# Cross attention with its first scores ahead, and four SBUF buffers shared by the five blocks

## The chip, the core and the metric

The kernel runs on one core of a Trainium2 chip. The metric is the time of one execution on the device in microseconds (us), the median of several runs. The core has five engines that run side by side and meet by semaphores: TensorE (PE, matmuls and transposes), VectorE (DVE), ScalarE (ACT), GpSimd (POOL) and SyncE (SP), which here issues nearly all transfers (DMAs) between HBM and the on-chip memory SBUF. Matmul results land in PSUM banks.

## What is computed

`x` is 8 sequences of 512 rows of 512 columns, `ctx_1024` 8 contexts of 77 rows. In the reference's words, shortened:

```python
x = x + cross_attention(layernorm(x), ctx_1024, mask)   # 16 heads of 32
x = x + layers(layernorm(x))                            # two of these:

def _layer(x, wqkv, qs, ksc, wo, lg, lb, w1, b1, w2, b2):
    h = shift_token(x)               # second half of the columns from the row above
    q, k, v = jnp.split(h @ wqkv, 3, axis=-1)            # 8 heads of 64
    q = l2norm(q) * qs
    k = l2norm(k) * ksc
    q, k = rotary_xpos(q, k)
    o = local_attention(q, k, v)     # softmax over the 256 keys up to the query
    x = x + o @ wo
    h = layernorm(shift_token(x)) * lg + lb
    a, g = jnp.split(h @ w1 + b1, 2, axis=-1)            # 1365 columns each
    x = x + (a * jax.nn.gelu(g, approximate=False)) @ w2 + b2
    return x
```

## The kernel before

Five blocks run one after another: cross attention, then for each of two layers local attention and the MLP. Between two blocks all engines meet at a barrier and the block's semaphores are cleared, so a block starts with empty queues. Blocks hand their rows on through HBM: cross attention writes `z0`, local attention reads `z` and writes `y`, the MLP reads `y` and writes the next `z` or adds to the output.

**Order.** Every block goes over the 8 sequences with `over_sequences` (L37): a loop of three turns with two sequences each, then the last two written out. Within a sequence each engine walks through steps `t` up to `LAST_STEP`. At step t it does a fixed set of work (scores of item t, exponentials, transposes of probabilities a few steps later) and whatever the list `ORDER` has at t. Its labels are the filler work of TensorE: `C` transposes the context, `K` and `V` project it, `Th` transposes the normalised rows, `q`, `k`, `v` are projections, `Ti` transposes the softmax's inverse sums, `o` is the output product of 128 rows. A label with a prime belongs to the next sequence, so that its projections are ready when it begins. Numbers are the 128-row or 128-column part. Before the loop, the work in `AHEAD_OF_LOOP` is done for the first sequence. An engine takes its instructions strictly in this order.

**Exactness.** Most matmuls are made of three (`matmul3`, L19 to L21): each operand is a rounded high part and a low part that is the difference. The high part of a weight is a copy with conversion (`w_hi`), the low part a subtraction on VectorE (`w_lo`, L1090 in local attention); the MLP has GpSimd do both, a chunk of 128 hidden columns at a time (L1263 to L1268), while the raw weights stream in.

**Cross attention** (L84 to L598). An item is four heads of 128 query rows, 16 items per sequence. TensorE makes its scores (L373, L375) in one of two banks `s_bank`; VectorE takes the largest per head with its sign turned, `minus_top` (L532); ScalarE makes the exponentials `prob` (L449), which frees the bank; TensorE transposes them and multiplies by `v`. The output product `o3` is the last filler of a sequence. Behind each `o` VectorE adds it to `x` (L522), takes statistics (L524, L526), GpSimd the root (L310, L313), and VectorE makes the normalised row `z` in two halves (L502). GpSimd adds the output bias to the next `x` (L280) once the rows are normalised, and writes the spread-out inverse (L286) that `Ti` transposes.

**Local attention** (L604 to L1105) begins with the load of the first rows (L726), two raw weights (L733), the rotary tables and the scales (L738 to L744). The rows are transposed (L834), rounded (`hT_hi`) and subtracted (`hT_lo`, L1007); q, k, v and their rotation follow. For 128 query rows, `inverse` (L1047) is transposed by `Ti` and copied by ScalarE to `inverseT` (L949); VectorE multiplies the sums by it to `oT` (L1055), and `oT_hi` (ScalarE, L954) and `oT_lo` (VectorE, L1060) feed `o` (L1010 adds it to `z`).

**MLP** (L1112 to L1449) begins with the load of rows and of the rows shifted by one (L1194 to L1198), the first weights (L1208, L1210), small columns (gain, offsets, biases; L1216 to L1224), then the other ten weight chunks, each when GpSimd has converted an earlier one. VectorE takes statistics (L1370 to L1374), GpSimd the root (L1252, L1254), VectorE the normalised `hn` (L1379, L1381), TensorE transposes (L1292), VectorE applies gain and offset (L1393), ScalarE rounds (L1344), VectorE subtracts (`hT_lo`, L1401), and the products `up` begin.

## Time and profile before

| | |
|---|---|
| median of 3 runs | 3602.68 us (3600.68 to 3603.43) |
| the profiled execution | 3606.64 us, its span 3605.0 us |
| mean granted TensorE clock | 0.973 of full |
| TensorE busy | 3390.5 us, 94% of the span |
| VectorE, ScalarE, GpSimd busy | 1670.1, 1265.7, 893.5 us |
| moved by DMA | 137.27 MB, mean 38 GB/s |

Busy time is that of the profiled execution; register, branch and semaphore instructions are not counted in it. Idle time of TensorE is what remains to be read: each waiting instruction carries in square brackets how long its engine stood idle before it and what released it. "issue" there means that nothing the profile shows was waited for. The granted clock is given as PEclk, 1.00 or 0.50, and as a mean where a stretch has both.

### The profile page before, as it was taken

What the parts mean: (1) busy time and instruction counts of PE and PEld (TensorE: products, weight loads), DVE (VectorE), ACT (ScalarE), POOL (GpSimd) and SP (SyncE); (2) the same over time, 40 slices, a digit from 0 to 9 for tenths busy, and PEclk for the clock granted to TensorE, in tenths of its full rate; (3) what the DMA queues carried; (4) which work ended last, traced back from release to release, by engine and by line L of the source; (5) the groups of instructions that cost most, each with busy time, mean ns of one, the idle gap of its engine ahead of it and who ended that gap; (6) DMA issues with size and microseconds to landing.
All of it is one profiled execution on the core that took longest, in us unless ns stands there. A gap on an engine that the chain in (4) does not pass through costs nothing. (4 is left out here: it accounts for less than half of the span.)

```text
span 3605.0 us, 54170 instructions
## 1 busy us (share of the span) xinstructions
PE 3390.5 (94%) x18464; PEld 2578.4 (72%) x18464; DVE 1670.1 (46%) x3634; ACT 1265.7 (35%) x3140; POOL 893.5 (25%) x785
## 2 busy tenths in 40 slices
PE   7988987999999959999999979999999699999998
PEld 5666665777777747777777757777776577777776
DVE  4555555556556544333332255555655433333332
ACT  4445454555555511111111145555554111111111
POOL 2112114444444442000000054444443610000000
PEclk9989998999999979999999989999999799999999
DMA  2111112000000032000000020000000411111100
GB/s 82 53 59 37 49 47 101 25 25 25 25 27 25 13 110 60 30 30 24 18 18 30 12 90 28 25 25 25 25 27 24 125 32 30 30 30 30 29 13 12
DMA packets 105985, 137.27 MB, mean 38 GB/s; under 512 B 21994, under 2 KB 50650, under 8 KB 105708
## 3 DMA queue, kind: packets, MB, share of 16 engines
q1 hardware_dynamic: 101100, 125.29, 10.6%
q0 software_dynamic: 4608, 8.39, 1.5%
q8 instruction: 161, 2.64, 0.3%
q14 instruction: 116, 0.95, 0.1%
HBM read 83.33 MB, written 50.33 MB: 37 GB/s over the span
## 5 line engine op out<-in xcount | busy, mean ns | idle before, releaser
L19 PE MATMUL up_mlp<-hT_hi_mlp,w_hi_mlp 128*128 128x512 f32 (+1 forms) x1408 | 562.6, 400 | 15.1 <-DVE hT_lo_mlp L1401 11.0
L20 PE MATMUL up_mlp<-hT_lo_mlp,w_hi_mlp 128*128 128x512 f32 (+1 forms) x1408 | 560.0, 398 | 0.0
L21 PE MATMUL up_mlp<-hT_hi_mlp,w_lo_mlp 128*128 128x512 f32 (+1 forms) x1408 | 559.7, 397 | 0.0
L1409 DVE SCALAR_TENSOR_TENSOR u_mlp<-up_mlp,b_col_mlp,gelu_mlp 128x512 f32<-128x512 f32 (+1 forms) x176 | 132.1, 751 | 882.2 <-ACT gelu_mlp L1352 882.2
L1352 ACT ACTIVATE gelu_mlp<-up_mlp,b_col_mlp 128x512 f32<-128x512 f32 (+1 forms) x176 | 120.9, 687 | 1023.2 <-PE up_mlp L21 1023.2
L963 ACT ACTIVATE prob_att<-score_att,low_att 128x384 f32<-128x384 f32 (+2 forms) x512 | 273.5, 534 | 240.4 <-DVE low_att L1033 189.1
L1033 DVE CUSTOM_DVE_ANT_0 score_att<-s_bank_att,mask_att,rnorm_att 128x384 f32<-128x384 f32 (+2 forms) x512 | 247.1, 514 | 237.8 <-PE s_bank_att L875 176.1
L19 PE MATMUL gen_att<-w_hi_att,hT_hi_att 128*128 128x512 f32 x768 | 320.3, 417 | 13.6 <-issue 9.7
L19 PEld LDWEIGHTS up_mlp<-hT_hi_mlp,w_hi_mlp 128*128 128x128 f32 (+1 forms) x1408 | 261.9, 186 | 91.5 <-DVE hT_lo_mlp L1401 14.5
L21 PEld LDWEIGHTS up_mlp<-hT_hi_mlp,w_lo_mlp 128*128 128x128 f32 (+1 forms) x1408 | 261.7, 186 | 69.6
L20 PEld LDWEIGHTS up_mlp<-hT_lo_mlp,w_hi_mlp 128*128 128x128 f32 (+1 forms) x1408 | 262.1, 186 | 67.1
L21 PE MATMUL gen_att<-w_hi_att,hT_lo_att 128*128 128x512 f32 x768 | 305.1, 397 | 1.5 <-issue 1.5
L20 PE MATMUL gen_att<-w_lo_att,hT_hi_att 128*128 128x512 f32 x768 | 305.5, 398 | 0.0
L791 POOL TENSOR_TENSOR rot_cos_att<-raw_att,tab_att 128x512 f32<-128x512 f32 x128 | 168.5, 1316 | 547.9 <-ACT raw_att L941 547.8
L19 PE MATMUL acc_mlp<-w_hi_mlp,u_hi_mlp 128*128 128x512 f32 (+1 forms) x704 | 281.8, 400 | 4.3 <-DVE u_lo_mlp L1413 4.3
L20 PE MATMUL acc_mlp<-w_lo_mlp,u_hi_mlp 128*128 128x512 f32 (+1 forms) x704 | 279.2, 397 | 0.0
L21 PE MATMUL acc_mlp<-w_hi_mlp,u_lo_mlp 128*128 128x512 f32 (+1 forms) x704 | 277.7, 394 | 0.0
L875 PE MATMUL s_bank_att<-kT_att,qT_att 64*128 64x384 f32 (+2 forms) x1024 | 201.6, 455 | 8.5 <-issue 2.7
L882 PE MATMUL t_bank_att<-ident,prob_att 128*128 128x128 f32 x1152 | 202.9, 286 | 0.4 <-ACT prob_att L963 0.4
L899 PEld LDWEIGHTS o_bank_att<-probT_att,v_att 128*64 128x64 f32 x2304 | 120.6, 136 | 105.4 <-issue 69.9
L797 POOL TENSOR_TENSOR turned_att<-rot_cos_att,rot_sin_att 128x512 f32<-128x512 f32 x128 | 168.4, 1315 | 102.6 <-DVE rot_sin_att L1024 101.0
L803 POOL TENSOR_TENSOR rnorm_att<-sumsq_att,minus_half 128x16 f32<-128x16 f32 x64 | 187.2, 2925 | 5.3
(154 smaller groups left out, 5948.1 us busy)
## 6 DMA issues: line engine op xcount, KB each, us to landing
z_att<-z SPq DMA_DIRECT2D x16, 1024.0 KB, 5.7
y<-z_att SPq DMA_DIRECT2D x64, 256.0 KB, 2.0
y_mlp<-y SPq DMA_DIRECT2D x16, 1024.0 KB
w_raw_mlp<-in_L_ffn_w_dram SPq DMA_DIRECT2D x60, 256.0 KB, 3.7
x_cross<-in_x_dram SPq DMA_DIRECT2D x8, 1024.0 KB, 5.6
out_dram<-x_cross SPq DMA_DIRECT2D x32, 256.0 KB, 2.0
z<-z_cross SPq DMA_DIRECT2D x32, 256.0 KB, 2.1
z<-y_mlp SPq DMA_DIRECT2D x32, 256.0 KB, 2.2
```

The source lines that it names most:

```text
L19: pe.matmul(out, lhs_hi, rhs_hi, start=first, stop=False)
L20: pe.matmul(out, lhs_hi, rhs_lo, start=False, stop=False)
L21: return pe.matmul(out, lhs_lo, rhs_hi, start=False, stop=last)
L791: pool.tensor_tensor(rot_cos[:, m, :].rearrange("p (h d) -> p h d", d=DH), raw[:, m, :].rearrange("p (h d) -> p h d", d=DH), tab[:, 2 * m, ...
L797: pool.tensor_tensor(turned[:, j % 2, m, :], rot_cos[:, m, :], rot_sin[:, m, :], ALU.add)\
L803: pool.tensor_tensor(rnorm[:, j, :], sumsq[:, j % 2, :], minus_half[:, :], ALU.pow).then_inc(rnorm_done, 1)
L875: pe.matmul(s_bank[i % 2][:, 0:N], qT[rows, h // 2, q * P:(q + 1) * P], kT[rows, h // 2, (q + 1) * P - N:(q + 1) * P], start=True, stop=Tr ...
L882: mm = pe.transpose(t_bank[i % 2][:, b * P:(b + 1) * P], prob[:, i % 4, b * P:(b + 1) * P], ident[:, :])
L963: act.activation(prob[:, i % 4, 0:N], score[:, i % 4, 0:N], ACT.Exp, bias=low[:, i % 4:i % 4 + 1], scale=-1.0, accum_out=total[:, q % 2, h ...
L1033: dve.tensor_tensor_reduce(score[:, i % 4, 0:N], s_bank[i % 2][:, 0:N], mask[:, KEYS - N:KEYS], rnorm[:, q, h:h + 1], 3e38, ALU.add, ALU.m ...
L1352: act.activation(gelu[0:r, :], bank[pair_of(p, place(c, after == 0)) + 1][0:r, :], ACT.Gelu, bias=b1_col[0:r, 1, c:c + 1]).then_inc(gelu_d ...
L1409: dve.scalar_tensor_tensor(out=u[0:r, :], in0=bank[pair_of(p, place(c, last))][0:r, :], scalar=b1_col[0:r, 0, c:c + 1], in1=gelu[0:r, :], ...
```

## The change

Four SBUF buffers are made once and handed to all blocks: `stage` (raw weights), `rows` (the first of the two row buffers), `rows_prev` (shifted rows) and `normal` (normalised rows; in local attention also `turned`). In a block's last sequence SyncE first issues the loads of the next block's first rows and first raw weights into them: for local attention the raw q and k weights, for the MLP the shifted rows and chunks 0 and 1. The next block counts its semaphores up instead of loading.

In its last sequence local attention takes the statistics of the MLP's first rows (VectorE, steps 21 to 27), GpSimd makes the root, and VectorE normalises them (steps 33 to 39). The MLP leaves out its own for sequence 0. At its start GpSimd makes `w_hi` of q, and TensorE waits for one more memset, behind it. `inverse`, `inverseT` and `oT` of local attention have one buffer instead of two, with waits to match.

In cross attention the scores and `minus_top` of items 0 and 1 of the next sequence are made at step 26 of the current one, `ORDER` and the step tables are set anew.

```diff
+def rows_of_first_sequence(sp, shared, rows_dram, landed):
+    sp.dma_start(shared["rows"][:, :, :], rows_dram[0, :, :].rearrange("(j p) d -> p j d", p=P)).then_inc(landed, 16)
...
+def qk_weights(sp, shared, wqkv, layer, landed):
+    K, D = wqkv.shape[1] // P, wqkv.shape[1]
+    raw = shared["stage"][:, :].rearrange("p (m k n) -> p m k n", m=2, k=K)
+    for m in range(2):
+        sp.dma_start(raw[:, m, :, :], wqkv[layer, :, m * D:(m + 1) * D].rearrange("(k p) n -> p k n", p=P)).then_inc(landed, 16)
...
+def mlp_weights(sp, shared, w1, w2, layer, c, r, landed):
+    K, HID, D = w1.shape[1] // P, w2.shape[1], w2.shape[2]
+    w1_raw, w2_raw = mlp_raw_weights(shared, K, D)
+    for side in range(2):
+        at = side * HID + c * P
+        sp.dma_start(w1_raw[:, c % 2, :, side, 0:r],
+                     w1[layer, :, at:at + r].rearrange("(k p) m -> p k m", p=P)).then_inc(landed, 16)
+    sp.dma_start(w2_raw[0:r, c % 2, :], w2[layer, c * P:c * P + r, :]).then_inc(landed, 16)
...
+def shifted_rows(sp, shared, y_dram, n, landed):
+    H = y_dram.shape[2] // 2
+    S, J, D = y_dram.shape[1], y_dram.shape[1] // P, y_dram.shape[2]
+    sp.dma_start(shared["rows_prev"][1:P, 0, :], y_dram[bass.ds(n, 1), 0:P - 1, H:D].rearrange("a p d -> p (a d)"))\
+      .then_inc(landed, 16)
+    sp.dma_start(shared["rows_prev"][:, 1:J, :],
+                 y_dram[bass.ds(n, 1), P - 1:S - 1, H:D].rearrange("a (j p) d -> p (a j) d", p=P)).then_inc(landed, 16)
...
-    ORDER = [(1, "C0'"), (1, "C1'"), (3, "K0'"), (5, "V0'"), (9, "Th0'"), (10, "Th1'"),
-             (10, "Ti0"), (12, "Th2'"), (13, "Th3'"), (14, "Ti1"), (15, "q0'"), (17, "o0"), (18, "Ti2"),
-             (19, "q1'"), (20, "q2'"), (21, "o1"), (22, "Ti3"), (24, "q3'"), (25, "o2"), (27, "o3")]
+    ORDER = [(1, "C0'"), (1, "C1'"), (3, "K0'"), (5, "V0'"), (9, "Th0'"), (9, "Ti0"), (10, "Th1'"),
+             (10, "Th2'"), (12, "Ti1"), (13, "Th3'"), (14, "o0"), (16, "q0'"), (17, "Ti2"), (19, "q1'"),
+             (19, "Ti3"), (20, "q2'"), (23, "o1"), (23, "o2"), (25, "q3'"), (29, "o3")]
...
+    FIRST_PAIR_STEP = 26
+    STATS_STEP = 4
+    NORMALISE_STEP = 7
+    INVERT_STEP = {6: 0, 10: 1, 14: 2, 18: 3}
+    SCALE_STEP = {10: 0, 15: 1, 19: 2, 23: 3}
+    SPLIT_STEP = {12: 0, 17: 1, 20: 2, 22: 3}
+    RESULT_STEP = {19: 0, 23: 1, 25: 2, 29: 3}
...
+            def load_for_next_block():
+                for j in range(J):
+                    sp.wait_ge(z_stored[j], 32)
+                sp.wait_ge(w_lo_done, 2)
+                rows_of_first_sequence(sp, shared, z_dram, ahead_in)
+                qk_weights(sp, shared, wqkv, 0, ahead_in)
             def step(n, p, after):
+                if after == 0:
+                    load_for_next_block()
...
-                pe.wait_ge(neg_done, n + 1)
                 for t in range(LAST_STEP + 1):
-                    if t < ITEMS:
+                    if 2 <= t < ITEMS:
                         scores(n, p, t)
+                    if t == FIRST_PAIR_STEP and after:
+                        pe.wait_ge(neg_done, n + 2)
+                        scores(n + 1, 1 - p, 0)
+                        scores(n + 1, 1 - p, 1)
...
+            scores(0, 0, 0)
+            scores(0, 0, 1)
...
-                    if t < ITEMS:
+                    if 2 <= t < ITEMS:
                         minus_tops(n, t)
+                    if t == FIRST_PAIR_STEP and after:
+                        minus_tops(n + 1, 0)
+                        minus_tops(n + 1, 1)
...
+            minus_tops(0, 0)
+            minus_tops(0, 1)
...
+    STATS_AHEAD, NORMALISE_AHEAD = {21: 0, 23: 1, 25: 2, 27: 3}, {33: 0, 35: 1, 37: 2, 39: 3}
...
+        z = [shared["rows"], sb("z", [P, J, D])]
...
+        turned = shared["normal"][:, :, :].rearrange("p (j m) d -> p j m d", j=2)
...
+        total, reciprocal, inverse = sb("total", [P, 2, HEADS]), sb("reciprocal", [P, 2, HEADS]), sb("inverse", [P, D])
+        inverseT, oT = sb("inverseT", [P, D]), sb("oT", [P, D])
...
-            load(0, 0)
-            weights(0)
-            weights(1)
+            sp.sem_inc(z_in[0], 16)
+            for m in range(2):
+                sp.sem_inc(w_in[m], 16)
...
+            def load_for_next_block():
+                sp.wait_ge(stored[0], 16 * J * NS // 2)
+                rows_of_first_sequence(sp, shared, y_dram, rows_ahead)
+                shifted_rows(sp, shared, y_dram, 0, rows_ahead)
+                sp.wait_ge(w_lo_done, 4)
+                for c in range(2):
+                    mlp_weights(sp, shared, w1, w2, layer, c, P, weights_ahead)
...
+            pool.tensor_scalar(w_hi[:, 0, :, :], w_raw[:, 0, :, :], 1.0, 0.0, ALU.mult, ALU.add).then_inc(w_q_hi_done, 1)
+            pool.memset(rows_prev[0:1, 0, :], 0.0).then_inc(edge_zero, 1)
...
+                    pool.wait_ge(moments_done, J)
+                    pool.tensor_tensor(rstd[:, :], moments[:, :, 1], consts["eps"][:, 0:J], ALU.add).then_inc(var_done, 1)
+                    pool.wait_ge(var_done, 1)
+                    pool.tensor_tensor(rstd[:, :], rstd[:, :], minus_half[:, 0:J], ALU.pow).then_inc(rstd_done, 1)
...
-            pe.wait_ge(edge_zero, 2)
+            pe.wait_ge(edge_zero, 3)
...
-                    act.wait_ge(oT_done, n * J + (j + 1))
-                    act.activation(inverseT[:, j % 2, :], src[:, :], ACT.Copy).then_inc(gen_free[g % 2], 1)
+                    act.wait_ge(oT_done, n * J + (j + 2))
+                    act.activation(inverseT[:, :], src[:, :], ACT.Copy).then_inc(gen_free[g % 2], 1)
...
-                    high_part(0)
...
+            def stats_for_next_block(j):
+                H = D // 2
+                dve.wait_ge(rows_ahead, 3 * 16)
+                dve.bn_stats(stats[:, j, 0, :], shared["rows"][:, j, 0:H]).then_inc(stats_done, 1)
+                dve.bn_stats(stats[:, j, 1, :], rows_prev[:, j, :]).then_inc(stats_done, 1)
+                dve.wait_ge(stats_done, 2 * j + 2)
+                dve.bn_aggr(moments[:, j, :], stats[:, j, :, :].rearrange("p a b -> p (a b)")).then_inc(moments_done, 1)
...
+            def normalise_for_next_block(j):
+                H = D // 2
+                dve.wait_ge(rstd_done, 1)
+                dve.tensor_scalar(next_normal[:, j, 0:H], shared["rows"][:, j, 0:H], moments[:, j, 0:1], rstd[:, j:j + 1],
+                                  ALU.subtract, ALU.mult)
...
-                dve.wait_ge(oT_lo_done, n * J + (q + 1))
-                dve.tensor_tensor(oT[:, q % 2, :], o_bank[q % 2][:, :], inverseT[:, q % 2, :], ALU.mult).then_inc(oT_done, 1)
+                dve.wait_ge(oT_lo_done, n * J + (q + 2))
+                dve.tensor_tensor(oT[:, :], o_bank[q % 2][:, :], inverseT[:, :], ALU.mult).then_inc(oT_done, 1)
...
+                    if t in STATS_AHEAD and after == 0:
+                        stats_for_next_block(STATS_AHEAD[t])
+                    if t in NORMALISE_AHEAD and after == 0:
+                        normalise_for_next_block(NORMALISE_AHEAD[t])
...
+                    dve.wait_ge(w_q_hi_done, 1)
...
+            sp.sem_inc(y_in[0], 3 * 16)
+            for c in range(2):
+                sp.sem_inc(w_in[c], 3 * 16)
...
-                    sp.wait_ge(hn_done, J)
...
+            def load_for_next_block():
+                sp.wait_ge(stored[0], 16 * J * NS // 2)
+                rows_of_first_sequence(sp, shared, z_dram, ahead_in)
+                sp.wait_ge(hT_lo_done, NS * K)
+                qk_weights(sp, shared, wqkv, layer + 1, ahead_in)
             def step(n, p, after):
+                if after == 0 and not accumulate:
+                    load_for_next_block()
...
-            root(0)
+            pool.sem_inc(var_done, 1)
+            pool.sem_inc(rstd_done, 1)
...
-            norm_stats(0, 0)
-            normalise(0, 0)
+            dve.sem_inc(stats_done, 2 * J)
+            dve.sem_inc(moments_done, J)
+            dve.sem_inc(hn_done, J)
```

The last sequence of the MLP block of layer 0 asks for the next layer's rows and weights in the same way.

**TensorE, cross attention, from one sequence to the next.** Before (`gen` banks hold filler results; the first row is the last matmul of o3, `c_rows` is the next context):

```order
L21 MATMUL gen1_cross<-w_hi_cross,oT_lo_cross 128x512
...
L373 MATMUL s_bank0_cross<-k_diag_cross,qT_cross 128x308
L375 MATMUL s_bank0_cross<-neg_cross,first_row_cross 128x308
...
L373 MATMUL s_bank1_cross<-k_diag_cross,qT_cross 128x308
L375 MATMUL s_bank1_cross<-neg_cross,first_row_cross 128x308
...
L334 MATMUL gen0_cross<-ident,c_rows_cross 128x77 x2
L334 MATMUL gen1_cross<-ident,c_rows_cross 128x77 x2
```

Afterwards (the scores on top stand between q3' and o3; the first `L19` row begins o3):

```order
L429 MATMUL s_bank0_cross<-k_diag_cross,qT_cross 128x308
L431 MATMUL s_bank0_cross<-neg_cross,first_row_cross 128x308
...
L429 MATMUL s_bank1_cross<-k_diag_cross,qT_cross 128x308
L431 MATMUL s_bank1_cross<-neg_cross,first_row_cross 128x308
...
L19 MATMUL gen1_cross<-w_hi_cross,oT_hi_cross 128x512
...
L390 MATMUL gen0_cross<-ident,c_rows_cross 128x77 x2
L390 MATMUL gen1_cross<-ident,c_rows_cross 128x77 x2
...
L429 MATMUL s_bank0_cross<-k_diag_cross,qT_cross 128x308
L431 MATMUL s_bank0_cross<-neg_cross,first_row_cross 128x308
...
L438 MATMUL t_bank0_cross<-ident,prob_cross 77x128 x4
...
L397 MATMUL gen0_cross<-cT_cross,w_kv_cross 128x77 x16
```

The first pair of scores moved ahead of o3; behind it now stand the context's transposes, items 2 and 3, transposes of `prob` and K0' (the `w_kv` row).

**VectorE, the end of the last sequence of local attention in layer 0.** Before:

```order
L1060 TENSOR_TENSOR oT_lo_att0<-oT_att0,oT_hi_att0 128x512
L1045 RECIPROCAL reciprocal_att0<-total_att0 128x8
L1047 COPY inverse_att0<-reciprocal_att0 128x512
L1040 COPY probT_att0<-t_bank1_att0 128x384
L1055 TENSOR_TENSOR oT_att0<-o_bank1_att0,inverseT_att0 128x512
L1060 TENSOR_TENSOR oT_lo_att0<-oT_att0,oT_hi_att0 128x512
L1010 TENSOR_TENSOR z_att0<-gen0_att0,z_att0 128x512
L1010 TENSOR_TENSOR z_att0<-gen1_att0,z_att0 128x512
```

Afterwards:

```order
L1167 TENSOR_TENSOR oT_lo_att0<-oT_att0,oT_hi_att0 128x512
L1144 TENSOR_SCALAR normal_shared<-rows_shared,moments_att0,rstd_att0 128x256
L1146 TENSOR_SCALAR normal_shared<-rows_prev_shared,moments_att0,rstd_att0 128x256
L1152 RECIPROCAL reciprocal_att0<-total_att0 128x8
L1154 COPY inverse_att0<-reciprocal_att0 128x512
...
L1144 TENSOR_SCALAR normal_shared<-rows_shared,moments_att0,rstd_att0 128x256
...
L1162 TENSOR_TENSOR oT_att0<-o_bank1_att0,inverseT_att0 128x512
L1144 TENSOR_SCALAR normal_shared<-rows_shared,moments_att0,rstd_att0 128x256
L1146 TENSOR_SCALAR normal_shared<-rows_prev_shared,moments_att0,rstd_att0 128x256
L1167 TENSOR_TENSOR oT_lo_att0<-oT_att0,oT_hi_att0 128x512
L1099 TENSOR_TENSOR z_att0<-gen0_att0,z_att0 128x512
L1099 TENSOR_TENSOR z_att0<-gen1_att0,z_att0 128x512
```

Four pairs of `normal_shared` instructions are new: one ahead of the last reciprocal, two (one shown by its first row) ahead of the last `oT`, one between it and its `oT_lo`.

**GpSimd, the start of local attention in layer 0.** Before:

```order
L764 MEMSET hT_hi_att0 128x4
L765 MEMSET hT_lo_att0 128x4
L768 MEMSET mask_att0 128x384
L771 AFFINE_SELECT mask_att0<-mask_att0 128x128
...
L778 TENSOR_TENSOR tab_att0<-tab_att0,scales_att0 128x256 x4
```

Afterwards:

```order
L847 TENSOR_SCALAR w_hi_att0<-stage_shared 128x2048
L848 MEMSET rows_prev_shared 1x256
L849 MEMSET hT_hi_att0 128x4
L850 MEMSET hT_lo_att0 128x4
L853 MEMSET mask_att0 128x384
...
L863 TENSOR_TENSOR tab_att0<-tab_att0,scales_att0 128x256 x4
```

The conversion of the whole q weight stands ahead of the three memsets now.

## Rows read from the trace of the kernel before

**Rows 1.** The page, part 1 (busy us) and 6 (DMA, us to landing).

```profile
PE 3390.5 (94%) x18464; PEld 2578.4 (72%) x18464; DVE 1670.1 (46%) x3634; ACT 1265.7 (35%) x3140; POOL 893.5 (25%) x785
...
y<-z_att SPq DMA_DIRECT2D x64, 256.0 KB, 2.0
```

**Rows 2.** TensorE's waits, grouped: line, releaser: us, times, longest.

```profile
PE up_mlp L1292 <- DVE hn_mlp L1381: 59.8, 8, 22.2
PE s_bank_cross L373 <- ACT prob_cross L449: 43.1, 33, 6.8
PE gen_att L834 <- DMA z_att<-z: 25.3, 2, 12.7
...
PE up_mlp L19 <- DVE hT_lo_mlp L1401: 11.0, 4, 4.5
```

**Rows 3.** By stretch: us, each engine's busy us, PEclk, DMA share, GB/s.

```profile
50.10:113.30 63.20, 60.47 (x422) 44.07 (x422) 36.02 (x78) 32.41 (x98) 10.85 (x16) 1.00 0.07 25
...
252.00:318.70 66.70, 64.52 (x412) 48.09 (x412) 35.22 (x76) 31.32 (x94) 10.83 (x16) 0.90 0.10 39
...
457.40:520.30 62.90, 60.60 (x408) 44.52 (x408) 34.84 (x76) 31.30 (x94) 10.84 (x16) 0.96 0.11 39
```

**Rows 4.** Timeline of TensorE, sequence begins: start, us, op [idle before <- releaser].

```profile
116.99 0.79 PE L373 MATMUL s_bank_cross<-k_diag_cross,qT_cross 128*128 128x308 f32 x2 [3.70 <-ACT prob_cross L449]
...
325.50 0.88 PE L373 MATMUL s_bank_cross<-k_diag_cross,qT_cross 128*128 128x308 f32 x1 [6.78 <-ACT prob_cross L449]
```

**Rows 5.** Timeline of VectorE, at the change of sequence and at the loop's turn.

```profile
246.82 0.69 DVE L522 TENSOR_TENSOR x_cross<-gen_cross,x_cross 128x512 f32<-128x512 f32 x1 [1.04 <-PE gen_cross L21]
...
250.45 0.84 DVE L532 TENSOR_REDUCE minus_top_cross<-s_bank_cross 128x4 f32<-128x308 f32 x2
...
323.88 0.86 DVE L532 TENSOR_REDUCE minus_top_cross<-s_bank_cross 128x4 f32<-128x308 f32 x2 [2.98 <-issue]
```

**Rows 6.** Timelines at the start of local attention: SyncE, TensorE, VectorE.

```profile
572.32 0.40 SPq L726 DMA_DIRECT2D z_att<-z  x1
...
578.04 1.94 PE L834 MATMUL gen_att<-ident,z_att 128*128 128x128 f32 x8 [12.60 <-DMA z_att<-z]
...
585.05 4.49 DVE L1090 TENSOR_TENSOR w_lo_att<-w_raw_att,w_hi_att 128x2048 fp32r<-128x2048 f32 x2 [1.04 <-ACT w_hi_att L987]
...
587.44 0.77 PE L19 MATMUL gen_att<-w_hi_att,hT_hi_att 128*128 128x512 f32 x1 [4.86 <-issue]
...
603.18 0.47 PE L19 MATMUL gen_att<-w_hi_att,hT_hi_att 128*128 128x512 f32 x1 [1.95 <-DVE w_lo_att L1090]
```

**Rows 7.** Timelines at the start of the MLP: SyncE, TensorE, VectorE, GpSimd.

```profile
1277.38 0.41 SPq L1194 DMA_DIRECT2D y_mlp<-y  x1
...
1286.34 0.44 SPq L1216 DMA_DIRECT2D g_col_mlp<-in_L_ffn_ln_g_dram  x1
...
1292.40 0.35 SPq L1224 DMA_DIRECT2D b_row_mlp<-in_L_ffn_b_dram  x1
...
1295.46 2.34 POOL L1266 TENSOR_TENSOR w_lo_mlp<-w_raw_mlp,w_hi_mlp 128x1024 fp32r<-128x1024 f32 x1
...
1311.58 5.16 DVE L1401 TENSOR_TENSOR hT_lo_mlp<-hn_mlp,hT_hi_mlp 128x512 fp32r<-128x512 f32 x3 [0.69 <-ACT hT_hi_mlp L1344]
...
1312.33 0.79 PE L19 MATMUL up_mlp<-hT_hi_mlp,w_hi_mlp 128*128 128x512 f32 x1 [4.51 <-DVE hT_lo_mlp L1401]
```

**Rows 8.** Busy time by stretch: near local attention's end, and the MLP's start.

```profile
1244.30:1257.70 13.40, 13.40 (x116) 9.04 (x114) 9.89 (x29) 9.65 (x27) 0.00 (x0) 1.00 0.06 21
...
1275.40:1319.80 44.40, 10.75 (x29) 7.27 (x30) 22.86 (x28) 2.19 (x4) 23.35 (x19) 0.50 0.65 180
```

**Rows 9.** Instructions on one tile, 1500 to 2070 us: ns min/median/max.

```profile
L1379 DVE TENSOR_SCALAR hn_mlp<-y_mlp,moments_mlp,rstd_mlp x20: 406/407/409, 1556.7 to 1940.3; 128x256 f32<-128x256 f32 x20
```

**Rows 10.** Timelines inside local attention: VectorE's product, ScalarE's next copy.

```profile
928.04 0.69 DVE L1055 TENSOR_TENSOR oT_att<-o_bank_att,inverseT_att 128x512 f32<-128x512 f32 x1 [0.38 <-issue]
...
940.20 0.59 ACT L949 ACTIVATE inverseT_att<-gen_att 128x512 f32<-128x512 f32 x1
```

113 lines of the change are left out of this document (59 added, 54 removed).

## The prediction, made before the changed kernel was run

> **What bounds the kernel now.** I read the page's part 1 first. TensorE is busy 3390.5 of 3605.0 us [rows 1], so the kernel ends when TensorE has done its matmuls, and what the change can win is TensorE's idle time (214.5 us) and the time for which its clock is at the lower of its two levels, 1.2 instead of 2.4 GHz. Next I read TensorE's waits by cause [rows 2]. Four causes hold 139 us. MLP: 59.8 us before the first transposes wait for VectorE's normalised rows, and 11.0 us before the first `up` products wait for `hT_lo`. Local attention: 25.3 us before the first transposes wait for the load of `z`. Each of these three is paid at the start of two blocks (the 8 and 4 waits of the MLP lines are 4 and 2 per block). Cross attention: 43.1 us wait for `prob`. Of these, 32.4 us lie at the seven changes of sequence: five of 3.7 to 3.9 us, of which the first is shown, and two of 6.8 us, of which the second is shown [rows 4]. The other 10 us are waits of 0.2 to 0.6 us. Other engines have room wherever TensorE is full: late in local attention VectorE works 9.89 of 13.40 us and GpSimd not at all [rows 8].
>
> **Cross attention, the change of sequence.** Before, the first scores of a sequence stand behind o3, the last product of the sequence ahead. Their bank is freed by an exponential, and that needs VectorE's `minus_top`, which stands behind the whole end of o3: sum, statistics, two normalisations. It runs from 246.82 to 250.45, that is 3.63 us [rows 5], and TensorE waits 3.70 [rows 4]. From `minus_top` at 323.88 to TensorE at 325.50 are 1.62 more, so the whole chain is 5.25. Afterwards two items of scores and their `minus_top` are done ahead of o3, and behind o3 TensorE first has both context transposes, scores 2 and 3, four `prob` transposes and K0', 28 matmuls, before it wants the bank that the late chain frees. At the mean of 60.47 / 422 = 0.14 us [rows 3] they are 4.0 us; K0' and the scores work on full fp32 and are longer than that (a score pair is 0.79 [rows 4]), and I take 5.7. The chain fits under it, so five waits go whole: 5 x 3.75 = 18.8. At the two turns of the loop VectorE stands still for a further 2.98 us with nothing to wait for [rows 5]. The change does not take this away, and 5.25 + 2.98 is 2.5 over the cover, which I leave at each of the two: 2 x (6.8 - 2.5) = 8.6. Sum 27.4.
>
> The clock comes on top. Where TensorE has waited, its clock is at 1.2 GHz for a while. The first sequence, with no wait ahead of it, runs 422 matmuls in 63.2 us at full clock; 412 at its pace are 61.7. The stretch behind one 3.7 us wait took 66.7 at 0.90, 5.0 more, and a later one 62.9 at 0.96, 1.2 more [rows 3]. With the waits gone I take 5.0 once and 1.2 at five more, 11.0, less 0.4 for the waits that stay. **Cross: -38.** Bounds: if the five short waits go with half a microsecond of clock each and nothing is won at the turns, it is -21. With the turns hidden too (5 more) and half of the 10 us of small waits gone by the new order of the fillers it is -(38 + 5 + 5) = -48.
>
> Moves with no cost: normalising one step earlier and `Ti1` two steps earlier. GpSimd's bias addition stands ahead of what `Ti1` reads and starts one step earlier with the normalisation; a wait there would be a small one in each sequence, which the bounds of cross take in.
>
> **Local attention, its start, twice.** Before: block begins at 572.32 with the load, transposes start at 578.04, 5.7 us later [rows 6]. Afterwards the rows lie in SBUF when the block begins, but TensorE waits until GpSimd has written `w_hi` of q (128x2048) and three memsets. The nearest row is a subtraction of two operands on VectorE, 4.49 us for two of this size [rows 6], thus 2.2 each; I take 1.9 for a one-operand GpSimd copy and 0.5 for memsets and start: transposes at +2.5. Gain 3.3. If GpSimd needs twice as long, it is 1.4; the memsets stand behind the copy, so its whole length is paid. From transposes to q0 TensorE idles 4.86 us, in which VectorE makes two parts `w_lo` after ScalarE's `w_hi` [rows 6]. Of two ScalarE copies one is left in this chain and the q part starts earlier: 1.0. The wait of 1.95 at 603.18 for `w_lo` of v, behind the table work, shrinks by 0.8, since the table and the scales are asked for with less in front of them. **-5.1 each, two blocks -10** (bounds 2 and 8 each). The second block's start costs the same by the grouped waits, 25.3 for two [rows 2].
>
> **MLP, its start, twice.** Before: block begins at 1277.38, `up` begins at 1312.33 and stops once more, 1.1 us; the group holds 11.0 us = 2 x 4.51 and two such stops [rows 2, 7]. That is 36.1 us from the start of the block. Afterwards rows, shifted rows, the weights of chunks 0 and 1 and the normalised rows lie there. Left is: TensorE's transposes, which can start at once; then VectorE's `L1393`, which needs the gain and bias columns. These are small loads issued from 1286.34 to 1292.75, 6.4 us for all of them [rows 7]; then the last needs some 2.0 us to land, as a store of 256 KB does [rows 1]: +8.4. At 0.44 us for each of seven issues, as the first of them takes, it is +5.1. I take +7.8, near the first, since the slow issues of the trace are of these loads themselves. The wait of 4.51 between the last transpose and `up` [rows 7] holds `L1393`, ScalarE's copy and the first `L1401`; I take 4.4, and 0.4 more for GpSimd's conversions beside it: `up` at +12.6. The weights are no bound: chunk 0 is converted in four pieces of at most 2.34 us [rows 7], 9.4 at the very most. Gain 36.1 - 12.6 = 23.5.
>
> What it costs: the last sequence of local attention has VectorE make 8 statistics and 8 half-row normalisations more. One takes 0.41 us [rows 9], so 6.6 us over the whole sequence, where VectorE has 3.5 free of 13.4 [rows 8]. The four pairs stand between the last products: one between `oT` and `oT_lo`, ahead of o3, where ScalarE's split leaves VectorE 0.7 idle. I count 0.6 us at the end and 0.9 for the statistics, 1.5 in all (0 to 3). GpSimd has nothing else there. **-22 and, for the second, which starts alike, -21: together -43** (bounds 16 and 26 each). At its start the clock is at the lower level throughout (0.50 over 44 us [rows 8]), before and after, so nothing else is won.
>
> VectorE's `L1401`, three in 5.16 us [rows 7], runs beside GpSimd's conversions, and the same holds of `L1379`, 0.41 us alone [rows 9]. The Trainium skill has the cause in "SBUF — State Buffer", section "Who interferes with whom": a VectorE instruction with two SBUF inputs contends with a GpSimd instruction that reads SBUF, and whoever issues second is blocked for the whole instruction. By that rule the first `hT_lo` can meet a 2.34 us conversion whole, and each MLP start would be up to 2.3 later than I say. The trace agrees that such work is slower in company.
>
> **The sum.** 38 + 10 + 43 = 91 us off. The profiled execution took 3606.6 (span 3605.0 and 1.6 around it), 3.9 above the median of 3602.7. 3606.6 - 91 = 3515.6; from the median 3511.7. I say **3512**.
>
> The Trainium skill, "Advanced Engine Details and Errata", section "Control Flow Timing", puts a compare-and-branch at about 108 ns. The trace shows 2.98 us of VectorE at the turn. By the page the residual of 2 x 2.5 at the turns would vanish and the sum be 96; the measurement decides.
>
> **Rivals.**
> (1) The change of sequence still waits on VectorE. If the exponential of item 2 comes 2 us later than I think, because VectorE first ends o3, five waits stay at about 2 and the clock falls all the same. Cross then gives 24 instead of 38: 3526. For it: the margin is only about 0.5 us by the lengths in the trace. Against: the chain of 3.63 us and `minus_top` are all that VectorE has.
> (2) The MLP starts later than +12.6, on its small loads or on GpSimd's hold of VectorE: 7 or 8 us more each, 3527. For it: slow issues in the trace, up to 4 us for one load.
> (3) The loads ahead bring nothing, since the clock or a first use (constants, ready counts) holds the blocks up as before, so that only cross gains: 3565.
> (4) Slower. `inverse`, `inverseT` and `oT` in local attention lose their second buffer. 64 query tiles pass through them (four of each of 8 sequences, two layers). ScalarE may copy the next `inverseT` only when VectorE's product has read the last. In the trace the product runs at 928.04 and the next copy at 940.20, 11.5 us of slack [rows 10]. Each tile would have to cost TensorE 91 / 64 = 1.4 us to consume the gain, and 2 us each give 3512 + 128 = 3640. It decides from where the copy comes within the chain product, split, subtraction (2.5 us); the slack speaks against it.
>
> **How the numbers follow.** Forecast 0.61 (3512; its terms' bounds, 116 and 57 us off, give 3487 to 3546), rival 1 0.19, rival 2 0.11, rival 3 0.04, rival 4 0.05. Rivals 1 and 2 lie inside the forecast's bounds. All at their bounds with 5 us for the spread of runs: the range is 3482 to 3552; outside it are rivals 3 and 4 and some of both together. 0.2% is 7 us, about what a measurement of this kernel tells from no change. Faster by more than that: all but rival 4 and a mix of rivals 3 and 4, 0.94. Within: 0.02. Slower: 0.04.
>
> **What would show it.** Cross: TensorE's waits for `prob` fall from 43.1 to about 15 us, and its seven changes show nothing but two of 2 to 3 us. Local attention: transposes 2 to 3 us behind the start of the block instead of 5.7, and released by GpSimd's memset. MLP: the 59.8 us line is gone; the first `up` stands 11 to 15 us behind the block's start, after a wait on VectorE. The clock at the MLP start stays at 0.50 for a shorter time. Wrong it would be if a new line of TensorE's waits on `inverseT` or `Ti` in local attention, or on GpSimd's bias addition in cross attention, came to over 10 us, or if VectorE's last sequence of local attention ran over by more than 3 us.

## The result, and the profile after

The changed kernel takes 3506.8 us (median of 4 runs, 3502.8 to 3509.6), the kernel before 3603.05 (median of 4); the ratio is 0.9733, 95% interval 0.9716 to 0.975. Predicted were 3512. The profiled execution has a span of 3507.9 us, 97.1 less than before.

The page, parts 1 and 2, after: busy time by engine, and the granted clock in 40 slices.

```profile
PE 3376.0 (96%) x18464; PEld 2571.9 (73%) x18464; DVE 1654.8 (47%) x3634; ACT 1260.4 (36%) x3138; POOL 907.2 (26%) x787
...
PEclk9999999999999999999999999999999999999999
```

No slice has a mean clock under 0.9 of full speed any more. TensorE is busy 14.5 us less for the same 18464 matmuls [rows 1], and idle 82.6 us less. The busy time is less mainly by the clock; the experiments e1 and e2 show a part that is not. Its waits after, grouped as in [rows 2]:

```profile
PE gen_att L924 <- POOL hT_lo_att L850: 18.3, 2, 9.5
PE up_mlp L19 <- DVE hT_lo_mlp L1515: 17.3, 4, 7.8
PE s_bank_cross L429 <- ACT prob_cross L511: 15.6, 22, 2.9
...
PE up_mlp L1406 <- DVEq L1556: 8.8, 2, 4.4
PE gen_att L19 <- issue: 8.7, 4, 3.7
...
PE gen_cross L390 <- DVE x_cross L584: 3.2, 5, 0.7
```

The line of 59.8 us is gone; its place has 8.8 us that are the change of block alone. The wait for `prob` fell from 43.1 to 15.6. The start of local attention fell from 25.3 to 18.3 and is now released by a memset of GpSimd. One line grew: the first `up` products wait 17.3 us for `hT_lo` instead of 11.0, since the wait there now holds all that is left of the MLP's start.

By blocks, each from the last matmul of the block ahead to its own last (us, from the timelines):

| | cross | local 0 | MLP 0 | local 1 | MLP 1 |
|---|---|---|---|---|---|
| before | 565.4 | 708.1 | 805.2 | 708.0 | 805.5 |
| after | 522.4 | 703.0 | 783.8 | 701.7 | 783.7 |
| predicted gain | 38 | 5.1 | 22 | 5.1 | 21 |
| gain | 43.0 | 5.1 | 21.4 | 6.3 | 21.8 |

The predicted 22 and 21 of the MLP hold 1.5 of work that is paid in local attention. Put where they are paid, 3.6 were forecast for each local block and 23.5 and 22.5 for the MLP blocks. Single traces scatter: with the same MLP code, the traces of e1, e2, e3 and e5 below have MLP blocks of 780.3 to 781.8 us.

**Cross attention.** The timeline of TensorE at the first change of sequence and at the first turn of the loop, after (before: [rows 4]):

```profile
111.14 0.35 PE L390 MATMUL gen_cross<-ident,c_rows_cross 77*128 77x77 f32 x2 [0.65 <-DVE x_cross L584]
...
111.59 0.79 PE L429 MATMUL s_bank_cross<-k_diag_cross,qT_cross 128*128 128x308 f32 x2
...
174.72 1.01 PE L429 MATMUL s_bank_cross<-k_diag_cross,qT_cross 128*128 128x308 f32 x2 [2.92 <-ACT prob_cross L511]
```

The five ordinary changes have no wait over 0.7 us; what is there is a transpose of the context that waits for VectorE to read the o2 or o3 bank. At the two turns 2.92 us are left, where I had left 2.5. But the engine is another one than I named. ScalarE at the same two places:

```profile
110.57 1.84 ACT L511 ACTIVATE prob_cross<-s_bank_cross,minus_top_cross 128x77 f32<-128x77 f32 x8 [3.59 <-PE gen_cross L390]
...
173.70 1.84 ACT L511 ACTIVATE prob_cross<-s_bank_cross,minus_top_cross 128x77 f32<-128x77 f32 x8 [6.41 <-issue]
```

At an ordinary change it makes the exponentials of items 0 and 1 right behind the context's transposes; at the turn it stands idle for 6.41 us instead of 3.59 with nothing to wait for in the end, and they come 3 us late. VectorE had made both `minus_top` by 168.38 and is not in this chain:

```profile
167.90 0.48 DVE L594 TENSOR_REDUCE minus_top_cross<-s_bank_cross 128x4 f32<-128x308 f32 x1 [0.16 <-PE s_bank_cross L431]
```

**The start of local attention**, after (before: [rows 6]), GpSimd and TensorE:

```profile
529.62 1.90 POOL L847 TENSOR_SCALAR w_hi_att<-stage_shared 128x2048 fp32r<-128x2048 f32 x1 [3.94 <-POOLq L174]
```

```profile
531.90 1.97 PE L924 MATMUL gen_att<-ident,rows_shared 128*128 128x128 f32 x8 [9.52 <-POOL hT_lo_att L850]
...
540.20 0.77 PE L19 MATMUL gen_att<-w_hi_att,hT_hi_att 128*128 128x512 f32 x1 [3.73 <-issue]
...
553.61 0.47 PE L19 MATMUL gen_att<-w_hi_att,hT_hi_att 128*128 128x512 f32 x1 [0.40 <-DVE w_lo_att L1204]
```

The conversion of the q weight takes 1.90 us, as estimated. The transposes stand 2.3 us behind the block's start instead of 5.7, the q product waits 3.73 instead of 4.86, and the `w_lo` of v costs 0.40 instead of 1.95.

**The start of the MLP**, after (before: [rows 7]), SyncE, TensorE and VectorE:

```profile
1229.92 0.39 SPq L1322 DMA_DIRECT2D g_col_mlp<-in_L_ffn_ln_g_dram  x1
...
1233.30 0.35 SPq L1330 DMA_DIRECT2D b_row_mlp<-in_L_ffn_b_dram  x1
```

```profile
1229.83 2.38 PE L1406 MATMUL up_mlp<-ident,normal_shared 128*128 128x128 f32 x10 [4.41 <-DVEq L1556]
...
1241.24 0.79 PE L19 MATMUL up_mlp<-hT_hi_mlp,w_hi_mlp 128*128 128x512 f32 x1 [7.79 <-DVE hT_lo_mlp L1515]
```

```profile
1236.55 2.97 DVE L1507 TENSOR_SCALAR normal_shared<-up_mlp,g_col_mlp,b_col_mlp 128x512 f32<-128x512 f32 x4 [10.40 <-DMA b_row_mlp<-in_L_ffn_b_dram]
...
1240.21 6.20 DVE L1515 TENSOR_TENSOR hT_lo_mlp<-normal_shared,hT_hi_mlp 128x512 fp32r<-128x512 f32 x4 [0.69 <-ACT hT_hi_mlp L1458]
```

TensorE begins with its 16 transposes at once and is through in 3.6 us. VectorE starts when the last of the seven small loads has landed, 6.7 us behind the block's start (predicted 7.8; the seven issues take 3.7 us instead of 6.4, and the last load lands 2.9 us behind its issue, where 2.0 had been taken), and `up` begins at +11.4, with one more stop of 0.85, thus +12.3 (predicted 12.6). The change of block itself takes 4.41 us between matmuls, where 3.9 lay before between the last matmul and the block's first load, and TensorE's clock stays at its lower level longer behind `up`:

```profile
1241.20:1250.40 9.20, 8.30 (x18) 5.81 (x19) 5.21 (x3) 0.54 (x2) 8.96 (x7) 0.50 0.80 247
```

At 0.50 for 9.2 us from the first `up`; before it was 7.5 us (to the end of the stretch in [rows 8], 1319.8).

### The profile page after: what moved, and what is told of

The parts are those of the page before. It is cut to its first block and busy times, and to the rows that moved or that the text cites. A ratio compares the mean times of both kernels' runs of the same rounds, so it can differ in the third digit from the quotient of the medians.

```text
span 3507.9 us, 54143 instructions
## 1 busy us (share of the span) xinstructions
PE 3376.0 (96%) x18464; PEld 2571.9 (73%) x18464; DVE 1654.8 (47%) x3634; ACT 1260.4 (36%) x3138; POOL 907.2 (26%) x787
## 5 line engine op out<-in xcount | busy, mean ns | idle before, releaser
L19 PE MATMUL up_mlp<-hT_hi_mlp,w_hi_mlp 128*128 128x512 f32 (+1 forms) x1408 | 564.2, 401 | 21.4 <-DVE hT_lo_mlp L1515 17.3
L19 PEld LDWEIGHTS up_mlp<-hT_hi_mlp,w_hi_mlp 128*128 128x128 f32 (+1 forms) x1408 | 262.7, 187 | 97.7 <-DVE hT_lo_mlp L1515 20.4
L19 PE MATMUL gen_att<-w_hi_att,hT_hi_att 128*128 128x512 f32 x768 | 320.5, 417 | 9.5 <-issue 8.7
L19 PE MATMUL acc_mlp<-w_hi_mlp,u_hi_mlp 128*128 128x512 f32 (+1 forms) x704 | 281.9, 400 | 4.3 <-DVE u_lo_mlp L1527 4.3
L882 POOL TENSOR_TENSOR normal_shared<-rot_cos_att,rot_sin_att 128x512 f32<-128x512 f32 x128 | 171.0, 1336 | 102.6 <-DVE rot_sin_att L1113 101.0
L1527 DVE TENSOR_TENSOR u_lo_mlp<-u_mlp,u_hi_mlp 128x512 fp32r<-128x512 f32 (+1 forms) x176 | 128.3, 729 | 133.3 <-ACT u_hi_mlp L1471 133.3
```

The costliest lines, as they stand in the source:

```text
L19: pe.matmul(out, lhs_hi, rhs_hi, start=first, stop=False)
L882: pool.tensor_tensor(turned[:, j % 2, m, :], rot_cos[:, m, :], rot_sin[:, m, :], ALU.add)\
L1527: dve.tensor_tensor(u_lo[0:r, b, :], u[0:r, :], u_hi[0:r, b, :].bitcast(FP32), ALU.subtract)\
```

## The experiments

All edits are on the changed kernel unless said otherwise; times are medians, with the ratio to the kernel before.

### The parts: e1, e2, e3

e1 puts cross attention back as it was, tables and scores:

```diff
-                    if t == FIRST_PAIR_STEP and after:
-                        pe.wait_ge(neg_done, n + 2)
-                        scores(n + 1, 1 - p, 0)
-                        scores(n + 1, 1 - p, 1)
...
-    ORDER = [(1, "C0'"), (1, "C1'"), (3, "K0'"), (5, "V0'"), (9, "Th0'"), (9, "Ti0"), (10, "Th1'"),
...
+    ORDER = [(1, "C0'"), (1, "C1'"), (3, "K0'"), (5, "V0'"), (9, "Th0'"), (10, "Th1'"),
...
```

> The changed kernel with cross attention's order, steps and scores as before; the loads ahead, the shared buffers and the local and MLP blocks as changed. Theory A (the parts add up: cross gave 43 us, the starts of the four later blocks 54): 3550 us, TensorE's waits for prob back at 43 us, cross attention 565 us long, the other blocks as in the changed kernel. Rival B (part of the gain is shared, for example because the loads for the next block run beside the rotated last sequence only without harm): the sum does not hold and the time is under 3540 or over 3560.

Measured: 3548.5 us (3544.9 to 3550.2), ratio 0.985 (0.9834 to 0.9867). Cross attention is 565.6 us long, its wait for `prob` 42.1 us. So 41.7 us of the gain are cross attention's, against the 43.0 read from the block lengths, and 54.6 are left for the four starts.

e2 takes the first half of that diff alone (no rotation, new `ORDER` and step tables); e3 the second half alone (rotation, old `ORDER` and step tables).

> The changed kernel, but scores and minus_top of items 0 and 1 are made at the start of their own sequence again; the new order of fillers and the new steps stay. Theory A (what gains is that the first scores no longer stand behind o3's chain): the seven waits at the changes of sequence return, 3.7 us five times and 6.8 twice, with the lower clock behind them, 3545 to 3552 us. Rival B (the new order of the fillers carries a good part of cross attention's gain): 3520 to 3535.

> The changed kernel with the first scores still made at step 26 of the sequence ahead, but the order of fillers and the steps of normalising, scaling, splitting and storing as before. Theory A (rotation is what gains, the order is trimming): 3507 to 3514 us, no wait over 1 us at the changes but for the two turns of the loop. Rival B (without the new order the pair's minus_top stands behind o2's sum and statistics on VectorE, and o3 at step 27 leaves too short a cover, so waits of 1 to 2 us come back at each change, and the lower clock with them): 3520 to 3535.

Measured: e2 3528.7 (3524.2 to 3537.6), ratio 0.9806; e3 3531.0 (3528.2 to 3538.8), ratio 0.9808. Both times rival B. Cross attention is 544.4 us in e2 and 548.1 in e3, against 565.6 with neither and 522.4 with both. So the new order of fillers is worth about as much as the rotation, 21 and 18 us each alone. Whether having both gives 4 to 5 us more is not shown: the same cross attention code took 565.4 us in the trace of the kernel before and 560.5 in that of e8 below, by its clock.

What the order does stands in the stretches between the waits at the changes. The first two full sequences (422 and 412 matmuls) of e1, and then of e2; columns as in [rows 3]:

```profile
51.14:114.30 63.16, 60.47 (x422) 44.06 (x422) 36.03 (x78) 32.32 (x98) 10.83 (x16) 1.00 0.07 25
118.00:180.23 62.23, 60.14 (x412) 44.38 (x412) 35.08 (x76) 31.30 (x94) 10.79 (x16) 0.97 0.12 42
```

```profile
50.60:112.08 61.48, 59.69 (x422) 44.29 (x422) 36.63 (x79) 32.16 (x98) 10.91 (x16) 1.00 0.08 29
115.54:175.84 60.30, 59.12 (x412) 43.92 (x412) 35.64 (x78) 31.16 (x94) 11.12 (x16) 0.97 0.14 49
```

A sequence is 1.7 and 1.9 us shorter at the same clock, by 0.9 us less idle time and 0.8 to 1.0 us less busy time: 14 us over eight. The waits at the ordinary changes were also 3.5 to 3.6 instead of 3.7 to 3.9 us, and the mean clock of the block was 0.97 instead of 0.96, which is most of the rest. That the same matmuls at the same clock are busy 0.8 us less I can't explain.

What rotation lacks without the new order is a wait that it opens itself. The first row is TensorE, the second VectorE in e3:

```profile
130.35 1.39 PE L426 MATMUL s_bank_cross<-k_diag_cross,qT_cross 128*128 128x308 f32 x2 [2.53 <-ACT prob_cross L508]
```

```profile
126.01 2.47 DVE L546 BATCH_NORM_STATS2 stats_cross<-x_cross 128x6 f32<-128x512 f32 x4 [2.67 <-DMA x_cross<-in_x_dram]
```

With the change of sequence closed, the statistics of the next rows at step 4 come before the load of `x` has landed; VectorE waits 2.67 us, and `minus_top` stands behind it. Three of the five ordinary changes in e3 are followed by such a wait, 2.5 to 2.9 us of TensorE each. In the changed kernel the same instruction waits at most 0.59, and in e1 it does not wait. It was not foreseen, neither in the sum nor in rival 1.

### The turns of the loop: e4, e11

e4 writes the eight sequences of cross attention out; e11 those of all blocks, together with the edits of e5 and e6.

```diff
+def every_sequence(eng, count, step):
+    for n in range(count):
+        step(n, n % 2, min(count - 1 - n, 2))
```

> The changed kernel with cross attention's eight sequences written out, with no loop. Theory A (the two waits of 2.9 us that are left lie at the turns of the loop and come from VectorE's idle 3 us there; the two stretches at the lower clock after them, 3.4 and 6.8 us, follow from them): both waits go, 3497 to 3501 us. Rival B (the longer code costs in fetching what the turns cost, at places that this trace does not show): 3505 or more.

Measured: 3512.6 us (3511.1 to 3515.4), ratio 0.9755 (0.9739 to 0.9771): about 6 us slower than the changed kernel, and rival B's range. And yet cross attention is 512.7 us instead of 522.4, as theory A had it: the two waits of 2.9 are gone, and the lower clock that followed. (The engine that came late at the turns was ScalarE, not VectorE as the expectation says.) What was won was lost in blocks whose source was not touched: MLP 0 took 790.2 instead of 783.8, local 1 712.0 instead of 701.7. TensorE, at turns of their loops:

```profile
1428.15 0.79 PE L21 MATMUL up_mlp<-hT_hi_mlp,w_lo_mlp 128*128 128x512 f32 x1 [1.92 <-issue]
...
2218.04 0.79 PE L971 MATMUL s_bank_att<-kT_att,qT_att 64*128 64x128 f32 x2 [2.41 <-issue]
```

It waits for nothing that the trace shows, in the middle of a group of matmuls. In the trace of the changed kernel no wait on issue at these turns is over 1.1 us. The source of these blocks is the same, so where their code lies is one thing that differs. That it is the cause is not shown: turns of local attention's loop in layer 1 cost about 2 us in other traces too, in the kernel before, where nothing had moved, and in e3:

```profile
2466.31 0.73 PE L875 MATMUL s_bank_att<-kT_att,qT_att 64*128 64x128 f32 x4 [1.98 <-issue]
```

```profile
2244.50 0.60 PE L962 MATMUL s_bank_att<-kT_att,qT_att 64*128 64x128 f32 x4 [1.92 <-issue]
```

Only the waits of 1.9 us at both turns of MLP 0, within the first group of `up`, are e4's alone.

> As the run with both edits, with all five blocks' eight sequences written out, so that no loop is left. With cross attention alone written out, cross attention became 9.7 us shorter, while the loops of three later blocks came to lose 1.4 to 3 us at turns where they had lost about 1. Theory A (that loss comes from where the loop's code lies when it is fetched anew at a turn; with no turn it is gone everywhere): 3480 to 3490 us, no wait on issue over 0.5 us after a block's first product. Rival B (long straight code must be fetched all the time and stalls at places of its own): 3500 or more.

Measured: 3478.8 us (3478.1 to 3480.2), ratio 0.9661 (0.9646 to 0.9676), 18.4 below its looped twin e9 and 1.2 below theory A's range. Behind the first products of the blocks TensorE has no wait on issue over 0.8 us; theory A had said 0.5. Cross attention is 512.0 us long, the MLP blocks 775.6 each (e9: 777.9 and 778.7). The page, part 3, counts the packets of instruction code (queue: packets, MB, share); the changed kernel, and then e11:

```profile
q8 instruction: 179, 2.93, 0.3%
q14 instruction: 117, 0.96, 0.1%
```

```profile
q8 instruction: 151, 2.47, 0.3%
q14 instruction: 86, 0.70, 0.1%
```

With every loop written out the program is longer, and yet less code is fetched. If a loop kept its code over a turn, the looped kernel would fetch less; so it fetches it anew.

### The starts: e5, e6, e7

```diff
e5
-            pool.tensor_scalar(w_hi[:, 0, :, :], w_raw[:, 0, :, :], 1.0, 0.0, ALU.mult, ALU.add).then_inc(w_q_hi_done, 1)
             pool.memset(rows_prev[0:1, 0, :], 0.0).then_inc(edge_zero, 1)
             pool.memset(hT_hi[:, :, 0:1].bitcast(FP32), 0.0).then_inc(edge_zero, 1)
             pool.memset(hT_lo[:, :, 0:1].bitcast(FP32), 0.0).then_inc(edge_zero, 1)
+            pool.tensor_scalar(w_hi[:, 0, :, :], w_raw[:, 0, :, :], 1.0, 0.0, ALU.mult, ALU.add).then_inc(w_q_hi_done, 1)
e6
-            dve.wait_ge(small_in, SMALL)
+            dve.wait_ge(columns_in, 32)
             transposed(0, 0, 0, 0, hT_first)
             transposed_lo(0, hT_first)
+            dve.wait_ge(small_in, SMALL - 32)
...
```

(e6 also gives these two loads the semaphore `columns_in`; e7 lets the MLP block take statistics and normalise its first rows itself, with the loads still ahead.)

> The changed kernel, but at the start of local attention GpSimd makes its three memsets first and the conversion of the whole q weight behind them. Theory A (the transposes wait 2.1 us for the memsets only because the conversion stands ahead of them, and the q product waits for the transposed rows and the low part of the weight behind them): transposes 0.4 us after the block's start, the q product 1.8 us earlier in both blocks, 3503 us in all. Rival B (the q product is held by the q weight's parts, not by the rows): transposes earlier, the q product where it was, 3506 to 3507.

Measured: 3500.2 us (3498.3 to 3502.5), ratio 0.972. TensorE:

```profile
533.50 1.94 PE L924 MATMUL gen_att<-ident,rows_shared 128*128 128x128 f32 x8 [7.83 <-POOL hT_lo_att L849]
...
541.77 0.77 PE L19 MATMUL gen_att<-w_hi_att,hT_hi_att 128*128 128x512 f32 x1 [3.73 <-issue]
```

The block starts at 532.86: transposes at +0.6, the q product at +8.9 instead of +10.6, 1.7 us, theory A. The time fell by 6.6, more than 2 x 1.7 and more than theory A's 3503. The rest is in MLP blocks that were not edited and take 780.7 and 780.6 here, 783.8 and 783.7 in the trace of the changed kernel; cross attention, not edited either, takes 3.3 more, 525.7. In the changed kernel the lower clock at the MLP's start comes in two pieces and here in one, and there a turn of each MLP loop, with a wait of 1.1 or 1.2 us on issue, has 3.4 us at 0.50 with it, which e5 has not. Runs of one kernel differ by such amounts (3502.8 to 3509.6), and differences of 3 us between two times say little.

> The changed kernel, but at the start of the MLP VectorE waits only for the gain and offset columns (two of the seven small loads, with a semaphore of their own) before it applies them. Theory A (the start is now held by the last of the seven small loads, which lands 6.7 us after the block's start; the transposes are through at 3.7 us and the two columns by 4.5): up begins 2 us earlier in both blocks, 3502 to 3503 us. Rival B (VectorE then runs its four products beside GpSimd's longest conversion and is held by it, so that what the loads give back is lost): under 0.7 us each, 3505.5 to 3507.

Measured: 3500.6 us (3499.3 to 3504.0), ratio 0.9724. VectorE, GpSimd and TensorE:

```profile
1233.67 2.97 DVE L1507 TENSOR_SCALAR normal_shared<-up_mlp,g_col_mlp,b_col_mlp 128x512 f32<-128x512 f32 x4 [7.46 <-PE up_mlp L1406]
...
1237.33 6.72 DVE L1515 TENSOR_TENSOR hT_lo_mlp<-normal_shared,hT_hi_mlp 128x512 fp32r<-128x512 f32 x4 [0.70 <-ACT hT_hi_mlp L1458]
```

```profile
1237.02 2.35 POOL L1380 TENSOR_TENSOR w_lo_mlp<-stage_shared,w_hi_mlp 128x1024 fp32r<-128x1024 f32 x1
```

```profile
1239.97 0.80 PE L19 MATMUL up_mlp<-hT_hi_mlp,w_hi_mlp 128*128 128x512 f32 x1 [6.41 <-DVE hT_lo_mlp L1515]
```

VectorE begins 2.9 us earlier than in the changed kernel, `up` only 1.3 (10.1 us behind the block's start instead of 11.4). The first `hT_lo` was issued 0.3 us behind the start of GpSimd's subtraction of 2.35 us, and `up` begins 0.6 us after that ended: between theory A and rival B, and rival B's mechanism. The time, 3500.6, is below the ranges of both; as in e5, that is more than two starts give, and single times of one kernel scatter by as much.

> The changed kernel with the loads for the MLP still made ahead, but statistics, root and normalising done by the MLP block itself at its start, as before; local attention's last sequence is free of them. Theory A (normalising ahead is worth more than the loads: at the block's start it takes 15.5 us beside GpSimd's conversions, of which the transposes' 3.6 can hide under none): the MLP starts 10 to 14 us later in both blocks, local attention ends 1.5 us sooner, 3525 to 3532 us. Rival B (the loads gave nearly all, and normalising would fit before the small loads land at 6.7 us): 3507 to 3512.

Measured: 3526.3 us (3524.7 to 3531.5), ratio 0.9795, theory A. TensorE:

```profile
1233.87 0.48 PE L1398 MATMUL up_mlp<-ident,normal_shared 128*128 128x128 f32 x1 [10.70 <-DVE normal_shared L1487]
...
1250.60 0.79 PE L19 MATMUL up_mlp<-hT_hi_mlp,w_hi_mlp 128*128 128x512 f32 x1 [4.51 <-DVE hT_lo_mlp L1507]
```

The block starts at 1227.4. With the later stop of 1.1 us `up` runs from +24.3, where it was +36.1 before and is +12.3 in the changed kernel. So of what an MLP start gained, one half is the loads (11.8 us) and one half normalising ahead (12.0). The local blocks are 701.5 and 700.9 us without the additional work on VectorE, 703.0 and 701.7 with it: it costs about 1 us.

### One buffer: e8

The kernel before with one buffer for `inverse`, `inverseT` and `oT`:

```diff
-                    act.wait_ge(oT_done, n * J + (j + 1))
-                    act.activation(inverseT[:, j % 2, :], src[:, :], ACT.Copy).then_inc(gen_free[g % 2], 1)
+                    act.wait_ge(oT_done, n * J + (j + 2))
+                    act.activation(inverseT[:, :], src[:, :], ACT.Copy).then_inc(gen_free[g % 2], 1)
...
```

> The kernel before, with inverse, inverseT and oT of local attention in one buffer each instead of two, and nothing else changed. Theory A (10 us of slack between a product and the next copy: no cost): 3602 to 3604 us, no wait of TensorE on Ti over 0.5 us. Rival B (64 query tiles pass through them; where the last products of a sequence lie close together the copy comes late): 0.3 us each, 3620.

Measured: 3602.9 us (3600.5 to 3608.9), ratio 1.0007 (0.9998 to 1.0017). Theory A; rival 4 of the prediction falls.

### Towards a faster one: e9, e10, e12

e9 is e5 and e6 together. e10 adds:

```diff
             for c in range(C):
+                if c == 1:
+                    pool.wait_ge(hT_lo_done, K)
```

> The two edits of the runs with the memsets first and with the columns first together, on the changed kernel. Theory A (they lie in different blocks and add: 1.7 us each in the two local blocks, 1.3 us each in the two MLP blocks, 6 us against the changed kernel by the traces, up to 12 by the single times, which hold chance in the clock too): 3497 to 3501 us. Rival B (one of the two single times was good luck of the clock, and together they give no more than one): 3501 to 3504.

> As the run with both edits, and in the MLP GpSimd begins its conversion of weight chunk 1 only when VectorE has made the four hT_lo of the first sequence. Theory A (in the run with the columns first VectorE's first product came 2.9 us earlier, but up only 1.3: the first hT_lo met GpSimd's 2.35 us conversion and was held for its whole length; with that gone hT_lo takes 0.7 us each): up 1.6 to 2 us earlier again in both blocks, 3494 to 3498 us, the four hT_lo in 2.8 us instead of 6 to 7. Rival B (chunk 1 now comes too late for the second up, or the pipeline of chunks slips for good): TensorE waits for w_ready by some us in both blocks, 3500 to 3515.

Measured, both within theory A: e9 3497.2 us (3494.5 to 3498.8), ratio 0.9709; e10 3495.7 us (3491.2 to 3498.8), ratio 0.9706. VectorE, and then TensorE, in e10:

```profile
1235.70 2.50 DVE L1517 TENSOR_TENSOR hT_lo_mlp<-normal_shared,hT_hi_mlp 128x512 fp32r<-128x512 f32 x4 [0.70 <-ACT hT_hi_mlp L1460]
```

```profile
1236.44 0.79 PE L19 MATMUL up_mlp<-hT_hi_mlp,w_hi_mlp 128*128 128x512 f32 x1 [4.51 <-DVE hT_lo_mlp L1517]
...
2209.18 0.60 PE L965 MATMUL s_bank_att<-kT_att,qT_att 64*128 64x128 f32 x4 [2.03 <-issue]
```

The four `hT_lo` take 2.50 us instead of 6.89 in e9, and `up` begins 8.2 us behind the block's start instead of 10.1: the mechanism is as theory A says. The total moved by 1.6 only, in times that scatter by more (e10: 3491.2 to 3498.8). In the traces the MLP blocks are 2.0 and 1.4 us shorter. The turn of local attention's loop with 2.03 us (the second row), and the next with 2.07, took nothing of the gain: e9 has waits of 2.00 and 2.35 us at the same two turns, the first here.

```profile
2210.60 0.61 PE L965 MATMUL s_bank_att<-kT_att,qT_att 64*128 64x128 f32 x4 [2.00 <-issue]
```

> The run with both edits and all loops written out, and GpSimd beginning weight chunk 1 of the MLP only behind the four hT_lo. Theory A (in the looped kernel this brought up 1.9 us earlier in each MLP block, but the total only 1.6, since code that lies elsewhere made two turns of the second local block 2 us each; with no turns the whole 3.8 must show): 3474 to 3476.5 us. Rival B (what the start gives is lost again on chunk 1 or by the clock, which rises later when TensorE works earlier): 3478 to 3480.

e12 is e11 with that wait. Measured: 3474.4 us (3472.7 to 3476.6), ratio 0.9645 (0.9632 to 0.9658), 4.4 below e11, theory A. Its MLP blocks are 2.4 and 2.8 us shorter than e11's. The reason that the expectation gives for the small gain of e10, two new turns of 2 us each, is wrong, since e9 had them; that e10's total moved so little is not explained beyond the scatter of single times. e12 is the fastest kernel of this study, 32 us under the changed one. Its page, part 1:

```profile
PE 3363.8 (97%) x18464; PEld 2564.7 (74%) x18464; DVE 1643.8 (47%) x3634; ACT 1250.7 (36%) x3132; POOL 902.6 (26%) x787
```

## Why the prediction held, and where it did not

The direction, the time (3512 against 3506.8) and the range held, but one step failed, and that the time came so near is in part luck. By its steps:

- **Cross attention, the waits.** 27.4 us were to go, and the wait for `prob` fell by 27.5; five changes closed, two turns kept 2.9 us. The engine at the turns was wrong. The prediction put them on VectorE's idle 2.98 us behind o3's chain of 5.25, wanted by the scores behind K0'. The trace shows ScalarE's own turn, and the scores of item 2. That the size came out near is luck; e4 shows that the turn is the cause. The short margin of the five ordinary changes held.
- **Cross attention, the order. This step failed.** "Moves with no cost" gave the new order of fillers nothing beyond a bound of 5 us. Without the rotation it is worth 20 us (e1 to e2) and with it 24 (e3 to the changed kernel); the rotation, priced at the whole 38, is worth 17.5 with the old order (e1 to e3) and 22 with the new (e2 to the changed kernel). It was priced as if the waits would close by it alone; with the old order it opens a wait on the load of `x`, as e3 shows. The sum came out since the two errors had opposite signs, and that is luck.
- **Cross attention, the clock.** 11 us taken. The busy time of the block fell by 16.5 (495.3 to 478.8), but this holds the 0.8 us per sequence of the new order as well, some 6 us, which are not clock. And the term itself scatters: the same code was busy 5 us less in e8 than in the kernel before, for the same matmuls. So 11 fits, and no more than that is shown. The block in the kernel before and in e8, columns as in [rows 3]:

```profile
0.00:565.40 565.40, 495.30 (x3296) 362.60 (x3296) 301.08 (x645) 264.56 (x787) 101.39 (x163) 0.96 0.16 55
0.00:560.50 560.50, 489.95 (x3296) 358.33 (x3296) 301.03 (x646) 264.66 (x787) 101.21 (x163) 0.96 0.16 55
```

- **Local attention.** 5.1 each, or 3.6 with the work for the MLP that is paid here; the blocks gave 5.1 and 6.3. The three terms came out near or above their size: 3.3 for the transposes (3.1 and 3.9), 1.0 for the q product (1.1), 0.8 for the `w_lo` of v (1.5).
- **MLP.** For the blocks themselves 23.5 and 22.5, measured 21.4 and 21.8. The start was 12.3 instead of 12.6. Two small items were not in the sum: 0.5 us more for the change of block, and in the first block 1.6 us more busy time (765.2 to 766.8), as TensorE works more at the lower clock (9.2 us behind `up`, and 3.4 at a turn). The work added to local attention was 1.5, some 1 measured. Together, 22 and 21 against a net of 20 to 21 in this trace.
- **The rule on the shared port.** The Trainium skill, "SBUF — State Buffer", section "Who interferes with whom", has a VectorE instruction with two SBUF inputs contend with a GpSimd instruction that reads SBUF, and the one that issues second blocked for the other's whole length. The pair e9 and e10 agrees: 6.89 us for four with GpSimd's conversions beside them, 2.50 without. In the changed kernel, where the small loads held VectorE, the up to 2.3 us that the prediction drew from the rule did not come: from the first `hT_lo` to `up` are 1.03 us, against 0.74 in e10. In e9 `up` came 1.9 us later than in e10.
- **The rule on the branch.** The Trainium skill, "Advanced Engine Details and Errata", section "Control Flow Timing", gives a compare-and-branch about 108 ns. The turns here cost 3 us in cross attention and up to 3 in the other blocks, by measurement; the branch itself can't be what is seen. That it is fetching of code is argued: the code packets of e11 are fewer, and in the trace of the changed kernel four of them start at 171.7 to 174.5 us, around ScalarE's late start at 173.70. For which engine they are is not shown.
- **Rivals.** 1 did not come in the changed kernel (no wait of about 2 us at the five changes), but its kind did in e3. 2: no. 3: no, e1 and e7 show the loads' worth. 4: no, e8.

## What to carry to other kernels

When a change moves work over a boundary and sets an order anew, measure the two apart: here each gave about half, and the sum alone would have shown neither. Take both ways of subtracting, and several runs of each. Once a wait is closed, look at what was asked for while it lasted; here it was a load that had hidden under it. At a block's start, count every wait that stands for a group of loads, and give those that are needed first a semaphore of their own.

## What was not expected

When the loop of one block was written out, two other blocks came out 6 and 10 us longer, with no edit to them, mostly by waits of 1 to 2.4 us on issue at turns of their loops and the lower clock there; why the turns cost more is open. Writing out all of them took 18 us off. And a product of 0.7 us on VectorE took up to 2.6 us beside GpSimd, so that a load that came 2.9 us earlier gave 1.3.
